# The end of a fused transformer kernel: one tile of the third chunk moves to ScalarE and GpSimd, and four experts of the last chunk are weighed behind their product

### What does this kernel compute?

```python
def moe_proj(p):
    y = jnp.einsum('nc,ech->neh', x, p)
    return jnp.einsum('ne,neh->nh', w, y)
q, k, v = ...                                    # moe_proj of three sets of weights
attn = jax.nn.softmax(scores, axis=-1)
o = jnp.einsum('bts,bsh->bth', attn, v).reshape(n, h)
z = jnp.einsum('ne,nh->enh', w, o)
out = jnp.einsum('enh,ehc->nc', z, o_proj)
x = x + out
```

### Which lines change?

Tile 11's four groups are no longer gathered by VectorE: ScalarE multiplies each expert's part by its weight (`late`), and GpSimd adds the parts up and adds them to `XT`. The first of these four stands on ScalarE between `softmax(3)` and `ptt(3)`. In the last chunk only experts 0 to 11 are weighed ahead of the product; experts 12 to 15 of its four tiles become groups 48 to 51, with `output` and `gather`. For them VectorE splits the attention output into halves behind the third `ZW`. The last sums now wait also for their tile's gather.

```diff
+        PRE, LATE = 12, 44
+        groups += [(3, b, 3) for b in range(4)]
+        WGT = [XF[:, 512 * i:512 * i + 512] for i in range(4)]
@@ tensor: output
-                q.wait_ge(*(("acc", 4 * (n - 2)) if n >= 3 else ("wts", 3)))
+                if n < 3:
+                    q.wait_ge("wts", 3)
+                elif LATE <= n - 3 < LATE + 4:
+                    q.wait_ge("late_w", n - 2 - LATE)
+                else:
+                    q.wait_ge("acc", 4 * (n - 2 if n - 3 < LATE else n - 6))
@@ tensor: the end
-            for e1 in range(12):
+            for e1 in range(PRE - 2):
                 for b in range(4):
                     weighed_output(e1, b)
-                if e1 in (0, 4):
-                    output(46 + (e1 == 4))
+                if e1 in (0, 1, 3, 5, 7, 9):
+                    output({0: 46, 1: 47, 3: 48, 5: 49, 7: 50, 9: 51}[e1])
             for b in range(4):
-                for e1 in range(12, 16):
+                for e1 in range(PRE - 2, PRE):
                     t = weighed_output(e1, b)
                 t.then_inc(S("tile"), 1)
@@ scalar: the end
+            def late(n):
+                c, b, g = groups[n]
+                t_ = 4 * c + b
+                q.wait_ge("prod_o", n + 1)
+                q.wait_ge("rw", c + 1)
+                if n == LATE:
+                    q.wait_ge("qkvmm", 12)
+                for i in range(4):
+                    e1 = 4 * g + i
+                    t = e.activation(WGT[n - LATE][:, bb_(i)], bank_o(n)[:, bb_(i)], ACT.Copy, scale=RW[:, t_, e1:e1 + 1])
+                t.then_inc(S("late_w"), 1)
             softmax(3)
+            late(44)
             ptt(3)
+            for n in range(45, 48):
+                late(n)
@@ vector: the end
             inverse_sum(3)
-            for e1 in range(16):
+            q.wait_ge("rs", 4)
+            tt(RW[:, 12:16, :], RW[:, 12:16, :], RS[:, 12:16].unsqueeze(2).to_broadcast([128, 4, 16]), ALU.mult).then_inc(S("rw"), 1)
+            for e1 in range(PRE):
...
                 tt(ZW[e1], BK[4][:, :], WR[16 + e1], ALU.mult).then_inc(S("zw"), 1)
-                if e1 in (1, 4, 7, 10):
-                    gather({1: 44, 4: 45, 7: 46, 10: 47}[e1])
+                if e1 == 2:
+                    e.tensor_copy(OT16[:, 0, cc(3)], BK[4][:, :]).then_inc(S("ot_hi3"), 1)
+                    q.wait_ge("ot_hi3", 1)
+                    tt(OT16[:, 1, cc(3)], BK[4][:, :], OT16[:, 0, cc(3)], ALU.subtract).then_inc(S("ot_lo"), 1)
+                if e1 in (6, 8, 10, 11):
+                    gather({6: 48, 8: 49, 10: 50, 11: 51}[e1])
             for b in range(4):
                 t_ = 12 + b
                 q.wait_ge("tile", b + 1)
-                q.wait_ge("rs", 4)
-                q.wait_ge("turned", 4)
+                q.wait_ge("acc", 4 * LATE + 4 * (b + 1))
                 stt(XT[:, bb_(t_)], BK_T[b][:, 0:128], RS[:, t_:t_ + 1], XT[:, bb_(t_)], ALU.mult, ALU.add).then_inc(S("done"), 1)
@@ gpsimd: the end
+            SUM = WGT[0]
+            for g in range(1, 4):
+                q.wait_ge("late_w", g + 1)
+                if g > 1:
+                    q.wait_ge("sum", g - 1)
+                e.tensor_tensor(SUM, SUM, WGT[g], ALU.add).then_inc(S("sum"), 1)
+            q.wait_ge("sum", 3)
+            e.tensor_tensor(SUM[:, 0:256], SUM[:, 0:256], SUM[:, 256:512], ALU.add).then_inc(S("sum"), 1)
+            q.wait_ge("sum", 4)
+            e.tensor_tensor(SUM[:, 0:128], SUM[:, 0:128], SUM[:, 128:256], ALU.add).then_inc(S("sum"), 1)
+            q.wait_ge("sum", 5)
+            q.wait_ge("turned", 3)
+            e.tensor_tensor(XT[:, bb_(11)], XT[:, bb_(11)], SUM[:, 0:128], ALU.add).then_inc(S("summed"), 1)
@@ sync: the stores
-                    q.wait_ge(*(("acc", 4 * groups.index((c, b, 3)) + 4) if c < 3 else ("done", b + 1)))
+                    q.wait_ge(*(("done", b + 1) if c == 3 else ("summed", 1) if t_ == 11 else ("acc", 4 * groups.index((c, b, 3)) + 4)))
```

More of the change, by code:

```diff
@@ L51 @@
      ("ffmm", 24), ("ffdown", 12), ("x3mm", 4), ("mlp_up", 16), ("prod_q", 60)),
-    (("down", 48), ("weffmm", 4), ("ret_amm", 1), ("fwt", 3), ("wbotmm", 8), ("zmm", 4), ("mlp_down", 16), ("prod_o", 48), ("tile", 4)),
+    (("down", 48), ("weffmm", 4), ("ret_amm", 1), ("fwt", 3), ("wbotmm", 8), ("zmm", 4), ("mlp_down", 16), ("prod_o", 52), ("tile", 4)),
     (("mean", 4), ("vvmm", 4), ("turn0", 1), ("turnw0", 1), ("qkvmm", 12)),
@@ L64 @@
     (("gated", 48), ("weff", 4), ("sin", 32), ("fw_lo", 3), ("k", 4), ("g", 8), ("x1", 4), ("l_max", 4), ("l_lo", 4),
-     ("ff_max", 24), ("gate16", 4), ("gated_ff", 5), ("ot_ff", 4), ("o_lo", 12), ("x2", 4), ("pp", 4), ("w2", 2), ("weighed", 64), ("zw", 16)),
+     ("ff_max", 24), ("gate16", 4), ("gated_ff", 5), ("ot_ff", 4), ("o_lo", 12), ("x2", 4), ("pp", 4), ("w2", 2), ("weighed", 64), ("zw", 12)),
     (("xg", 4), ("kadd", 4), ("l_hi", 4), ("gated16_0", 1), ("o_max", 4), ("o_hi", 12), ("x4", 4), ("zlo", 64)),
@@ L69 @@
     (("const", 2), ("sh_lo", 2), ("sim_sq", 1), ("ffs", 4), ("k_out", 4)),
-    (("x_lo", 4), ("xq", 4), ("quant", 12), ("ot_lo", 3)),
-    (("route", 30), ("router", 114), ("rw", 3), ("done", 4)),
+    (("x_lo", 4), ("xq", 4), ("quant", 12), ("ot_lo", 4)),
+    (("route", 30), ("router", 114), ("rw", 4), ("done", 4)),
     (("chosen", 5), ("l1p", 1), ("relm", 1), ("cos", 32), ("p16", 8)),
@@ L840, in weighed_output @@
                     q.wait_ge(*(("qv_out", 8), ("k_out", 4), ("qv_out", 8), ("ptt", 4))[b])
-                return e.matmul(BK_T[b][:, 0:128], ZW[e1][:, bb_(b)], WO[:, bb_(e1)], start=(e1 == 0), stop=(e1 == 15), skip_group_check=True)
-            for e1 in range(12):
+                return e.matmul(BK_T[b][:, 0:128], ZW[e1][:, bb_(b)], WO[:, bb_(e1)], start=(e1 == 0), stop=(e1 == PRE - 1), skip_group_check=True)
+            for e1 in range(PRE - 2):
                 for b in range(4):
                     weighed_output(e1, b)
-                if e1 in (0, 4):
-                    output(46 + (e1 == 4))
+                if e1 in (0, 1, 3, 5, 7, 9):
+                    output({0: 46, 1: 47, 3: 48, 5: 49, 7: 50, 9: 51}[e1])
             for b in range(4):
-                for e1 in range(12, 16):
+                for e1 in range(PRE - 2, PRE):
                     t = weighed_output(e1, b)
@@ L1743, in gather @@
                 t_ = 4 * c + b
+                first = n if n < LATE else n - 4
                 q.wait_ge("prod_o", n + 1)
@@ L1749, in gather @@
                     if g or i:
-                        q.wait_ge("acc", 4 * n + i)
+                        q.wait_ge("acc", 4 * first + i)
                     stt(XT[:, bb_(t_)], bank_o(n)[:, bb_(i)], RW[:, t_, e1:e1 + 1], XT[:, bb_(t_)], ALU.mult, ALU.add).then_inc(S("acc"), 1)
```

### What did one profiled run look like?

How to read it: one execution, slowest core, us unless ns; L and a number is a source line. 1 busy time by engine, 2 the same in 40 slices (tenths; PEclk the granted TensorE clock), 3 DMA queues, 4 the chain that set the end, 5 groups by cost and what they waited for, 6 DMA issues and landing times.

```text
span 485.5 us, 9701 instructions
## 1 busy us (share of the span) xinstructions
PE 435.0 (90%) x3783; PEld 302.5 (62%) x3783; DVE 411.2 (85%) x919; ACT 244.7 (50%) x446; POOL 63.3 (13%) x77
## 2 busy tenths in 40 slices
PE   8999999998898989202999999999999999999997
PEld 6447998987357654000389867667666555655576
DVE  6997889786698769999866789986998999989786
ACT  5976554474767549893666463336224222422110
POOL 0007000000690706300090000000000000000000
PEclk9999999999999999755899999999999999999999
DMA  8979996960560005303330025637753000000000
GB/s 274 355 304 395 388 383 280 372 269 10 166 174 1 1 0 159 101 14 124 122 99 1 1 76 189 212 139 248 259 195 97 7 12 7 5 7 7 5 7 28
DMA packets 24629, 66.71 MB, mean 137 GB/s; under 512 B 3108, under 2 KB 6567, under 8 KB 24455
## 3 DMA queue, kind: packets, MB, share of 16 engines
q1 hardware_dynamic: 24144, 65.98, 37.7%
q10 hardware_dynamic: 438, 0.11, 0.1%
HBM read 38.68 MB, written 1.18 MB: 82 GB/s over the span
## 4 chain that ended last, share of the span: by engine, by line
PE 29%; DVE 22%; issue 4%; ACT 1%; DVEq 0%; ACTq 0%
PE bk L764 10%; DVE XT L1751 6%; PE bk L772 5%; DVE X L1739 3%; PE bk L809 3%; DVE RA L1779 3%; PE bk L631 2%; DVE RA L1558 1%; DVE WK L1600 1%; PE bk L784 1%; PE bk L674 1%; PE bk L640 1%; PE bk L691 1%; DVE QS L1466 1%; PE bk L700 1%
## 5 line engine op out<-in xcount | busy, mean ns | idle before, releaser
L764 PE MATMUL bk<-X,RB 128*128 128x512 f16 x384 | 94.6, 383 | 0.7 <-DVE X L1739 0.4
L1069 ACT ACTIVATE X<-RA 128x512 f16<-128x512 f32 x64 | 40.3, 630 | 101.2 <-DVE RA L1779 83.9
L1751 DVE SCALAR_TENSOR_TENSOR XT<-bk,WK,XT 128x128 f32<-128x128 f32 x192 | 67.0, 349 | 5.4 <-issue 0.2
L764 PEld LDWEIGHTS bk<-X,RB 128*128 128x128 f16 x384 | 37.1, 99 | 42.3 <-DVE X L1739 1.6
L772 PEld LDWEIGHTS bk<-RB,X 128*128 128x128 f16 x768 | 48.8, 99 | 15.4 <-issue 0.6
L772 PE MATMUL bk<-RB,X 128*128 128x128 f16 x768 | 53.8, 220 | 0.0
L1739 DVE TENSOR_TENSOR X<-RA,X 128x512 f16<-128x512 f32 x64 | 43.9, 685 | 1.3 <-ACT X L1069 1.3
L905 ACT ACTIVATE WK<-bk 128x512 f32<-128x512 f32 x48 | 28.6, 595 | 27.5 <-PE bk L418 21.7
L809 PE MATMUL bk<-RB,RA 128*128 128x512 f16 x144 | 38.8, 379 | 0.9 <-DVE RA L1796 0.9
L1366 DVE SCALAR_TENSOR_TENSOR RB<-WK,WCOL,bk 128x512 f32<-128x512 f32 x32 | 23.7, 744 | 10.1 <-ACT WK L905 10.1
L418 PE MATMUL bk<-X,RC 128*128 128x128 f16 x480 | 29.7, 219 | 0.0
(11 more groups left out here) (345 smaller groups left out, 884.9 us busy)
## 6 DMA issues: line engine op xcount, KB each, us to landing
RC<-RA SPq DMA_DIRECT2D x20, 768.0 KB, 5.2
STG<-RA SPq DMA_DIRECT2D x8, 768.0 KB, 5.4
RC<-expert_weights SPq DMA_DIRECT2D x22, 256.0 KB, 6.0
RC<-in_wx SPq DMA_DIRECT2D x7, 768.0 KB, 7.8
X<-in_w SPq DMA_DIRECT2D x8, 512.0 KB, 3.5
RA<-RA SPq DMA_DIRECT2D x4, 768.0 KB, 5.1
STG<-expert_weights SPq DMA_DIRECT2D x12, 256.0 KB, 5.9
QT<-expert_weights SPq DMA_DIRECT2D x8, 256.0 KB, 5.0
```

Source lines behind the costliest of these rows:

```text
L764: t = e.matmul(BK[m][:, :], P16[:, wp, wo:wo + 128], ZH[:, n % 4, xp, :], start=(e1 == 0 and i == 0), stop=(e1 == 15 and i == 2))
L1069: e.activation(ZH[:, r, 0, :], zf[r], ACT.Copy).then_inc(S("z_hi"), 1)
L1751: stt(XT[:, bb_(t_)], bank_o(n)[:, bb_(i)], RW[:, t_, e1:e1 + 1], XT[:, bb_(t_)], ALU.mult, ALU.add).then_inc(S("acc"), 1)
```

### How long did it take before?

| | |
|---|---|
| time, median of 3 | 487.17 us |
| profiled execution: time, span | 487.26 us, 485.5 us |
| busy in 464.49 to 483.42 us (18.93 us) | TensorE 17.17, VectorE 16.30, ScalarE 0.00, GpSimd 0.00 us |
| granted TensorE clock in that stretch | 1.00 |
| `output`: three matmuls at L809, end of the chain | 0.65 us |
| a 128x512 copy PSUM to SBUF on VectorE (L1803) | 0.69 us |
| a 128x512 addition-like operation on GpSimd (L1863) | 1.17 us |
| a store of one tile, issue to landing | 1.5 us |

### Faster or slower?

About level: a run takes 0.29% less time than it did.

The changed kernel takes 486.28 us, the median of 20 runs, against 487.58 us for the kernel before in as many runs. The ratio is 0.9971, with a 95% interval of 0.9957 to 0.9985: faster by 0.29%, about 1.4 us. The profiled execution took 486.05 us and spans 484.0 us, where that of the kernel before spans 485.5 us. The granted TensorE clock is 1.00, the 2.4 GHz level, in the last 26 us of both.

A forecast was written before the change was run, and what follows sets the result against it. VectorE and TensorE were taken to share the end; laid out step by step, the last sum ends at 481.8 us, 1.6 us before 483.42 us, giving 485.6 us, with a range of 484.6 to 486.8.

The forecast's parts named there:

- the last sum: End of the last chunk on VectorE: forecast to end at 481.8 us, 1.6 us before the earlier 483.42 us.
- What bounds: End of the kernel: VectorE and TensorE share the load, VectorE weighing and gathering first, then TensorE's remaining matmuls.
- first late product: Last chunk: TensorE hands over the first new product near 471.6 us, and VectorE waits 0.6 us for it.
- The balance: Last chunk: VectorE drops 2.4 us of weighings and adds the split; TensorE drops 3.7 us, adds 2.6 us; 1.1 us each.
- The slip at the softmax: Four ScalarE operations of 0.36 us before the last chunk's eviction move it to 463.5 us, everything behind by about 0.9 us.
- the start of the first weighing: Last chunk on VectorE: the first weighing was laid out at 465.4 us.
- the last gather: Last chunk on VectorE, behind the last weighing near 478.9 us: forecast to end at 480.4 us.
- The tail on VectorE: Behind the last weighing: a gather (1.5 us) and four sums (1.4 us) bound, shrinking 3.6 us to about 2.9 us.
- The rival: GpSimd and ScalarE slow VectorE's operations from 465 to 475 us by a quarter: 2.5 us lost, 488.1 us; slower: 0.07.
- off the path: GpSimd at the end: idle before, done by about 474 us at 1.2 us per 512-wide addition, not on the path.

### Why was the prediction right?

The kernel became faster by about 1.4 us, where 1.6 us (0.3%) had been forecast. The main cause is the move of one tile's four gathers from VectorE to ScalarE and GpSimd. Times are counted here from VectorE's maximum over the last chunk's scores, which stands ahead of every difference. With the move alone the span ends 24.19 us behind it, with the whole change 24.26 us, without either 25.72 us. The other half, weighing four of the last 16 experts behind their product, adds nothing to the end when the tile has moved, and alone made the kernel 3.1 us slower. The time itself, 486.28 us, lies 0.7 us above the 485.6 us of the forecast; 0.4 us of that is the kernel before, which took 487.58 us in these runs and 487.17 us in those that the forecast started from. That the forecast gain came within 0.2 us is in part luck: it put the last sum 0.5 us too late, since it sized short operations in a row too long, and left out 0.6 us at the last stores. It did not separate the halves, so it did not see which one carries the gain.

**What bounds.** The prediction said that VectorE and TensorE share the end, with VectorE's alternation of weighings and gathers in front, then a tail of matmuls. That is what stood there: VectorE on the chain to 479.82 us. It also had VectorE wait 0.6 us for TensorE's first late product, which was 0.96 us. Taking 4 x 1.41 us of gathers off VectorE brought only 1.5 us, because TensorE's own work then bounds: 64 matmuls of 0.2225 us and two products of 0.65 us are 15.5 us, and with the tile alone moved the chain shows 15.9 us of TensorE from the first weighed matmul to the last, where it had been 17.8 us before. Of that 2.0 us, 0.5 us went to a later start.

**The balance.** The prediction set the four gathers of the moved tile against those of the late experts. Then it took 2.4 us of weighings off VectorE and added 1.3 us for the split, and on TensorE took 3.7 us and added 2.6 us: 1.1 us less on each. For the whole change the sizes hold: the weighings stand at 0.60 us from one to the next, the split took 0.68 and 0.69 us, a product 0.65 us, a matmul 0.2225 us (so TensorE's saving is nearer 1.0 us). But the sum hides what each half does to VectorE: the move takes 5.6 us off it, the late experts put 4.6 us back. And what is saved is not what arrives. TensorE's last product must be gathered before the last sums, so the way behind it is one gather and four sums, 2.5 us, where with the tile alone moved only one sum of 0.35 us stands behind TensorE's last matmul. From its first weighed matmul to that point TensorE needs 13.1 us in place of 15.9 us, 2.8 us less, and the way behind it is 2.2 us longer. The last sum came 0.6 us sooner, and the stores took those back.

**The slip at the softmax.** The prediction had the eviction of the transposed softmax wait for four ScalarE operations of 0.36 us, and everything behind it 0.9 us later. The mechanism was right and the size was off: moved behind the eviction, they gave back 0.50 us at the first weighing and 0.50 us at the last sum. The mistake was to add durations. Four of them took 1.15 us together, the last of them 0.40 us, so they follow each other every (1.15 - 0.40) / 3 = 0.25 us. The error of 0.46 us in the start of the first weighing did not reach the end of the forecast, by luck: from there to the first late product the prediction had 6.2 us, and it was 6.5 us (464.94 to 471.46 us), so that the last gather was forecast only 0.1 us late. The Trainium skill, in "VectorE: DVE Perf Modes", section "The TRN2 errata", puts a ScalarE operation that reads PSUM at 172 cycles plus one per element, at 1.2 GHz. For 128 elements that is an estimate of 0.25 us. This case's trace agrees for the spacing (0.25 us), not for the length of a single one (0.38 us).

**The tail on VectorE.** The forecast had one gather of 1.5 us and four sums of 1.4 us end at 481.8 us. It was a gather and four sums, but the sums, no longer waiting for TensorE, took 1.12 us together, 0.26 us from one to the next, and the last ended at 481.34 us. The step that was mis-sized is the same as above: four operations in a row at the length of a single one. The four operations of a gather are as long, but each adds to the result of the one before and waits for it, and they stand 0.38 us apart.

**What was left out.** The prediction carried the whole gain at the last sum to the end of the kernel. It was 2.0 us there, and 1.5 us at the end. Four tiles finished 0.26 us apart meet a queue that takes 0.44 us for each store; the last store starts 0.58 us after its tile. With two of the four stores issued from ScalarE's queue the way from the last sum to the end fell from 2.66 to 2.08 us, which shows it. The end then came 23.68 us behind the maximum, 0.5 us sooner than with the tile alone moved, so what the late experts gain is lost in the stores and can be had back there. The Trainium skill, in "DMA: Bandwidth & Descriptors", section "Issuing engines are not separate DMA queues", says that issuing from several engines only saves the sequencer's time to start each DMA, usually small beside the DMA itself. The trace agrees with the first half; here that time is 0.44 us per store of 64 KB that lands 1.5 to 1.6 us after its issue, and at the very end of a kernel it is on the path.

**The rival.** The prediction's way to a slower kernel was that ScalarE and GpSimd at work would stretch VectorE's operations by a quarter, 2.5 us. They did not: these are VectorE's groups behind 464 us, before and after (line, engine, operation, names, shapes, count, busy us, mean ns):

```profile
L1751 DVE SCALAR_TENSOR_TENSOR XT<-bk,WK,XT 128x128 f32<-128x128 f32 x16 | 5.6, 348 | 0.4
L1817 DVE TENSOR_TENSOR QT<-bk,RC 128x512 f32<-128x512 f32 x3 | 1.9, 681 | 0.0
```

```profile
L1777 DVE SCALAR_TENSOR_TENSOR XT<-bk,WK,XT 128x128 f32<-128x128 f32 x16 | 5.6, 350 | 1.4 <-PE bk L818 1.0
L1845 DVE TENSOR_TENSOR QT<-bk,RC 128x512 f32<-128x512 f32 x3 | 2.0, 681 | 0.0
```

Of the gathers only the first stands beside GpSimd, and its four operations take 1.51 us, as against 1.50 us before. GpSimd needed 1.27 us for each 512-wide addition and was done at 473.43 us, 7 us before the first store of the last chunk, so it was off the path as forecast.

What stays open: each position from the maximum rests on one trace, so 0.1 us is not to be read from the table. That the move alone and the whole change do not differ at the end (24.19 and 24.26 us) is shown to that precision only; the times agree with it, 1.6 us and 1.4 us below the kernel before, with intervals that overlap. The move alone with its last stores split over two queues was not run.

### What carries over to other kernels?

When one engine is relieved, look at what the next one has to do in the same stretch: 5.6 us taken off VectorE were worth 1.5 us, since TensorE had 15.5 us of work in a path of 17.8 us. Account for each part of a change by itself: here the late experts took 1.0 us off TensorE and put 4.6 us on VectorE, which had room for them only since the other half had taken 5.6 us away. They also lengthened the tail behind TensorE's last work, and so were worth 0.6 us at the last sum and nothing at the end. Size a run of short operations by their spacing in the trace rather than by their single length, and look whether each waits for the one before, and carry the sum on to the last store: outputs that finish closer together than the queue takes for a store wait for each other.

### What did the runs show of the hardware?

ScalarE's 128x128 operations from PSUM with a scale per partition last 0.36 to 0.45 us each (median 0.38 us) and follow each other every 0.25 to 0.26 us; VectorE's last sums last 0.34 us and follow every 0.26 us when nothing holds them up, and the equally long operations of a gather, each waiting for the one before, every 0.38 us. A store of 64 KB occupies SyncE's queue for 0.33 to 0.43 us (once 0.54 us), and four in a row start 0.44 us apart on average. With two of them on ScalarE's queue the four took 1.13 us (481.68 to 482.81 us) in place of 1.76 us. An fp32 addition of 128x512 takes 1.27 us on GpSimd, while a weighing of the same size lasts 0.68 us on VectorE and the next starts after 0.60 us. VectorE's weighings and gathers did not become longer while GpSimd was adding (681 ns before and after, 348 and 350 ns).
